# Activation biases as constants in the instruction, in a convolution, attention and scan kernel

## The edit

Each activation whose bias is 0 or the norm's epsilon takes the number itself as its bias. The tiles that held these numbers, and the GpSimd memsets that filled them, are gone, and semaphores that the last memset signalled are signalled by the memset before it. Scales given as tiles stay as they are, and so do biases that differ from channel to channel. The diff, cut to its core:

```diff
-            nc.gpsimd.memset(consts[:, 0:1], LN_EPS)
-            nc.gpsimd.memset(consts[:, 1:2], 0.0)
...
             def deviation(k):
                 act.wait_ge(var_ready, k.q + 1)
-                nc.scalar.activation(log_var[:], stat_ps[:], ACT.Ln, bias=consts[0:P, 0:1]).then_inc(ln_done, 1)
+                nc.scalar.activation(log_var[:], stat_ps[:], ACT.Ln, bias=LN_EPS).then_inc(ln_done, 1)
                 act.wait_ge(ln_done, k.q + 1)
-                nc.scalar.activation(stat_ps[:], log_var[:], ACT.Exp, scale=-0.5, bias=consts[0:P, 1:2]).then_inc(r_ready, 1)
+                nc.scalar.activation(stat_ps[:], log_var[:], ACT.Exp, scale=-0.5, bias=0.0).then_inc(r_ready, 1)
...
                 nc.scalar.activation(prod[n % PRODS][:], raw[k.p][:, 0, dy:dy + ROWS, dx:dx + WW], ACT.Identity,
-                                     scale=wdw[:, 0, t:t + 1], bias=consts[:, 1:2]).then_inc(prod_ready, 1)
+                                     scale=wdw[:, 0, t:t + 1], bias=0.0).then_inc(prod_ready, 1)
...
                 nc.scalar.activation(da_of(x, n), dt[x.n % DT_DEPTH][:], ACT.Exp, scale=a[:, x.tile, o:o + 1],
-                                     bias=zero[:, 0:1]).then_inc(da_ready, 1)
+                                     bias=0.0).then_inc(da_ready, 1)
...
             for i in range(BCS_DEPTH):
-                nc.gpsimd.memset(bcs[i][:], 0.0)
-            nc.gpsimd.memset(zero[:, 0:1], 0.0)
-            nc.gpsimd.memset(zero[:, 1:2], 1.0).then_inc(const_ready, 1)
+                last = nc.gpsimd.memset(bcs[i][:], 0.0)
+            last.then_inc(const_ready, 1)
...
-            nc.gpsimd.memset(mean_w[:], 1.0 / C)
-            nc.gpsimd.memset(consts[:, 0:1], LN_EPS)
-            nc.gpsimd.memset(consts[:, 1:2], 0.0).then_inc(w_ready, 1)
+            nc.gpsimd.memset(mean_w[:], 1.0 / C).then_inc(w_ready, 1)
```

More of the change, by code:

```diff
@@ L97, in __init__ @@
         self.wsa = sb("wsa", [P, 2, TAP_ROWS])
-        self.consts = sb("consts", [P, 2])
         self.zeros = sb("zeros", [LO, PLANES_SIZE // LO // ZERO_PARTS])
@@ L156, in attention_statistics @@
         head_conv = sb("head_conv", [P, 2, 3, C])
-        consts = sb("consts", [Q, 2])
         x_sum = sb("x_sum", [P, NPX])
@@ L362, in _ @@
             nc.gpsimd.memset(ahead.mean_w[:], 1.0 / C)
-            nc.gpsimd.memset(ahead.consts[:, 0:1], LN_EPS)
-            nc.gpsimd.memset(ahead.consts[:, 1:2], 0.0)
             for padded in ahead.raw_lo + ahead.raw_hi:
@@ L730, in end @@
                 act.wait_ge(fin_v, b * FIN_V + 6)
-                nc.scalar.activation(nqs[:], nq[:], ACT.Sqrt, bias=consts[0:P, 1:2])
-                nc.scalar.activation(nks[:], nk[:], ACT.Sqrt, bias=consts[0:P, 1:2]).then_inc(fin_s, 1)
+                nc.scalar.activation(nqs[:], nq[:], ACT.Sqrt, bias=0.0)
+                nc.scalar.activation(nks[:], nk[:], ACT.Sqrt, bias=0.0).then_inc(fin_s, 1)
                 nc.scalar.preload_act_table_set("natural_log_exp_and_others")
@@ L930, in attention_and_mlp @@
         w1_high, w1_low, w2_high, w2_low = ahead.w1_high, ahead.w1_low, ahead.w2_high, ahead.w2_low
-        wsa, consts, mt_lo, mt_hi, x1, wv = ahead.wsa, ahead.consts, ahead.mt_lo, ahead.mt_hi, ahead.x1, ahead.wv
+        wsa, mt_lo, mt_hi, x1, wv = ahead.wsa, ahead.mt_lo, ahead.mt_hi, ahead.x1, ahead.wv
         raw_lo, raw_hi = ahead.raw_lo, ahead.raw_hi
@@ L1255, in deviation @@
                 act.wait_ge(var_ready, k.q + 1)
-                nc.scalar.activation(log_var[:], stat_ps[:], ACT.Ln, bias=consts[:, 0:1]).then_inc(ln_done, 1)
+                nc.scalar.activation(log_var[:], stat_ps[:], ACT.Ln, bias=LN_EPS).then_inc(ln_done, 1)
                 act.wait_ge(ln_done, k.q + 1)
-                nc.scalar.activation(stat_ps[:], log_var[:], ACT.Exp, scale=-0.5, bias=consts[:, 1:2]).then_inc(r_ready, 1)
+                nc.scalar.activation(stat_ps[:], log_var[:], ACT.Exp, scale=-0.5, bias=0.0).then_inc(r_ready, 1)
             def split_xg_high(k):
@@ L1428, in gate_and_scan_inputs @@
         LO, HI, PAIR = 128, 64, 2 * ROWS
-        mean_w, consts, x2, raw_lo, raw_hi = ahead.mean_w, ahead.consts, ahead.x1, ahead.raw_lo, ahead.raw_hi
+        mean_w, x2, raw_lo, raw_hi = ahead.mean_w, ahead.x1, ahead.raw_lo, ahead.raw_hi
         ones, w_in, cw, cb, w_x = own_ahead.ones, own_ahead.w_in, own_ahead.cw, own_ahead.cb, own_ahead.w_x
@@ L2080, in selective_scans @@
         skip_sum = sb("skip_sum", [LANES, 2])
-        zero = sb("zero", [LANES, 2])
         bt = sb("bt", [LANES, BT_DEPTH, BY_POOL, UNIT])
@@ L2522, in start @@
                 act.wait_ge(a_capped, 1)
-                nc.scalar.activation(a[:], a_log[:], ACT.Exp, bias=zero[:, 0:1]).then_inc(a_exp, 1)
+                nc.scalar.activation(a[:], a_log[:], ACT.Exp, bias=0.0).then_inc(a_exp, 1)
                 act.wait_ge(a_ready, 1)
@@ L2696, in output_projection @@
         w_out = sb("w_out", [P, 2, C])
-        consts = sb("consts", [P, 2])
         DEEP = OUT_DEPTH
@@ L2888, in deviation @@
                 act.wait_ge(yr_done, k.q)
-                nc.scalar.activation(rstd[:, 0], stat_ps[1][:], ACT.Ln, bias=consts[:, 0:1]).then_inc(ln_done, 1)
+                nc.scalar.activation(rstd[:, 0], stat_ps[1][:], ACT.Ln, bias=LN_EPS).then_inc(ln_done, 1)
                 act.wait_ge(ln_done, k.q + 1)
-                nc.scalar.activation(rstd[:, 1], rstd[:, 0], ACT.Exp, scale=-0.5, bias=consts[:, 1:2]).then_inc(r_ready, 1)
+                nc.scalar.activation(rstd[:, 1], rstd[:, 0], ACT.Exp, scale=-0.5, bias=0.0).then_inc(r_ready, 1)
             def square(k):
```

## The program it belongs to

```python
def l0(x):                                  # attention and MLP
    x1 = layernorm(x, g1, b1)               # over channels, eps 1e-5
    qkv = conv3x3_depthwise(conv1x1(x1, w_qkv), w_dw)
    q, k, v = split(qkv, 3)
    attn = l2norm(q) @ l2norm(k).T * temp   # over all pixels, per head
    attn = softmax(conv2d(attn, w_head))
    x2 = x1 + conv1x1(attn @ v, w_proj)
    y = layernorm(x2, g2, b2)
    y = gelu(gelu(y @ w_fc1.T + b_fc1) @ w_fc2.T + b_fc2)
    return x2 + y * sigmoid(conv2d(y, w_sa, b_sa))

def l1(x):                                  # selective scans in 4 directions
    xn = layernorm(x, ln_w, ln_b)
    xc, z = split(in_proj_w @ xn, 2)
    xc = silu(conv3x3_depthwise(xc, conv_w) + conv_b)
    # per direction, along the pixels, 4 states:
    dt = softplus(dt_proj_w @ dts + dt_proj_b)
    h = exp(dt * A) * h + dt * Bv * u       # A = -exp(A_log)
    y = sum_over_states(h * Cv) + Ds * u
    y = layernorm(sum_over_directions(y), out_norm_w, out_norm_b)
    return x + out_proj_w @ (y * silu(z))
```

## Baseline

| what | us |
|---|---|
| timed executions | 3011.96 (median), 3007.03, 3117.73 |
| profiled execution, the span of its slowest core, which is its own time | 3010.4 |
| the spans of its 8 cores | 2991.2 to 3010.4 |

### Its profile

How to read it: one execution, slowest core, us unless ns; L and a number is a source line. 1 busy time by engine, 2 the same in 40 slices (tenths; PEclk the granted TensorE clock), 3 DMA queues, 4 the chain that set the end, 5 groups by cost and what they waited for, 6 DMA issues and landing times. The chain is left out here.

```text
span 3010.4 us, 32216 instructions; the slowest of 8 cores (2991.2 to 3010.4 us)
## 1 busy us (share of the span) xinstructions
PE 2466.6 (82%) x7876; PEld 1158.8 (38%) x7876; DVE 2572.7 (85%) x2735; ACT 2359.5 (78%) x3304; POOL 2214.9 (74%) x1527
## 2 busy tenths in 40 slices
PE   6999999699999978887748887776888777777868
PEld 3444554345555533332212222433123444443322
DVE  5989999888888627889858899999999898999968
ACT  3999999467777747887767888888888899999833
POOL 4988998455555545777736676998679999999953
PEclk9999999699999979998878999999999888899989
DMA  3242222044444334654345530002611333332257
GB/s 101 79 123 78 75 79 64 10 119 119 119 121 112 90 84 137 173 160 128 120 108 77 83 57 23 15 14 82 179 51 56 81 88 90 86 85 67 72 137 215
DMA packets 206375, 282.69 MB, mean 94 GB/s; under 512 B 47104, under 2 KB 94944, under 8 KB 204048
## 3 DMA queue, kind: packets, MB, share of 16 engines
q1 hardware_dynamic: 206192, 280.63, 36.3%
HBM read 173.69 MB, written 106.68 MB: 93 GB/s over the span
## 5 line engine op out<-in xcount | busy, mean ns | idle before, releaser
L2351 POOL TENSOR_TENSOR d_hc<-d_h,d_hc 128x512 f32<-128x512 f32 (+2 forms) x384 | 624.6, 1630 | 148.8 <-DVE d_h L2414 108.3
L2414 DVE TENSOR_TENSOR_SCAN d_h<-d_da,d_h,d_b_ps 128x512 f32<-128x512 f32 x495 | 611.3, 1267 | 15.0 <-issue 8.3
L2627 PE MATMUL d_y_ps<-d_hc,d_ident 128*128 128x256 f32 (+1 forms) x1280 | 495.9, 514 | 66.1 <-POOL d_hc L2351 65.3
L2482 ACT ACTIVATE d_da<-d_dt,d_zero,d_a 128x512 f32<-128x512 f32 x512 | 382.5, 805 | 0.4
L395 POOL TENSOR_TENSOR a_qk<-a_qk,a_prod 128x512 f32<-128x512 f32 x264 | 335.3, 1270 | 48.3 <-ACT a_prod L670 29.3
L2396 DVE TENSOR_TENSOR d_b_ps<-d_b_ps,d_du 128x1024 f32<-128x1024 f32 (+1 forms) x272 | 311.6, 1146 | 30.4 <-POOL d_du L2326 16.1
L2627 PEld LDWEIGHTS d_y_ps<-d_hc,d_ident 128*128 128x128 f32 x1280 | 244.7, 206 | 221.7 <-issue 130.9
L445 DVE SCALAR_TENSOR_TENSOR a_both_acc<-a_raw,a_wdw,a_both_acc 128x512 f32<-128x512 f32 x462 | 309.6, 746 | 0.0
L794 PE MATMUL a_qkv_ps<-a_x,a_wqkv 96*128 96x512 f32 (+1 forms) x640 | 309.2, 608 | 0.1
L2493 ACT COPY d_hc<-d_c_ps 128x512 f32<-128x512 f32 (+2 forms) x320 | 239.7, 749 | 80.7 <-PE d_c_ps L2587 79.1
L2326 POOL TENSOR_TENSOR d_du<-d_dt,d_u 128x512 f32<-128x512 f32 x176 | 248.5, 1412 | 50.9 <-ACT d_dt L2472 30.2
(11 more groups left out here) (265 smaller groups left out, 5648.7 us busy)
## 6 DMA issues: line engine op xcount, KB each, us to landing
d_bt<-dts_turned SPq DMA_DIRECT2D x64, 512.0 KB, 5.0
h_x<-x SPq DMA_DIRECT2D x64, 384.0 KB, 5.1
a_x_in<-in_x SPq DMA_DIRECT2D x32, 384.0 KB, 3.5
x<-a_x SPq DMA_DIRECT2D x32, 384.0 KB, 3.0
v<-a_v_raw SPq DMA_DIRECT2D x32, 384.0 KB, 4.0
x<-b_x SPq DMA_DIRECT2D x32, 384.0 KB, 3.3
y<-b_y SPq DMA_DIRECT2D x32, 384.0 KB, 3.2
n_y<-y SPq DMA_DIRECT2D x32, 384.0 KB
```

What stands on the lines that cost most here:

```text
L2351: nc.gpsimd.tensor_tensor(c, states, c, ALU.mult).then_inc(hc_ready, 1)
L2414: nc.vector.tensor_tensor_scan(x.run(h[x.p][:, n]), x.run(da_of(x, n)), x.run(bt_of(x)[:, n - x.by_dve] if by_pool else b_ps[:, n]), initi ...
L2482: nc.scalar.activation(da_of(x, n), dt[x.n % DT_DEPTH][:], ACT.Exp, scale=a[:, x.tile, o:o + 1], bias=zero[:, 0:1]).then_inc(da_ready, 1)
L2627: last = nc.tensor.matmul(out, ident[:], hc_of(x)[:, state], start=(state == 0 and not (x.o and x.columns)), stop=(state == STATES - 1))
```

## Forecast, written ahead of the run

It took ScalarE as busiest in the attention stage, with other engines close, and GpSimd as pacing the late scans. Gains of 17, 5, 1 and 1 us sum to 24 us, giving 2988 us, range 2964 to 3011 us.

## On the chip

Run time went down by 1.1%.

The changed kernel takes 2975.86 us (median), the kernel before 3011.96 us. The ratio is 0.9887, with a 95% interval of 0.987 to 0.9904: 34 us less. The ratio leaves out executions in which one half of the chip ran at a lower clock (3117.73 and 3138.36 us before, 3137.27 us after), and the two medians, 36 us apart, do not.

What follows compares the result with a forecast made beforehand.

Steps and rivals of the forecast that it cites:

- The price of the tile: ScalarE activations reading SBUF: a bias tile costs some 80 to 90 ns each, from 1062 ns without and 1142 ns with one.
- The gate stage got no term: Gate stage: the prediction listed no gain for it in its sum of 24 us.
- The MLP gains nothing: MLP stage: no gain from the change, stated without a reason.
- The attention stage: Attention stage: ScalarE sheds 0.85 us a chunk, 27 us over 32 chunks; other engines take part, so 17 us counted.
- the late ones: Late scans: GpSimd busy 359 of 377 us, waiting little for ScalarE; 5 us counted of the 18 it idles.
- The earlier ones: Earlier scans: ScalarE mostly waits for TensorE, so 1 us of gain.
- GpSimd sets the pace: Late scans: GpSimd, busy 359 of 377 us against ScalarE's 351, limits them; 5 us of gain.
- The last stage and the memsets: Chain of the last stage and the absent memsets: 1 us of gain together.
- The rival: ScalarE running ahead: SBUF access contention and lower TensorE clock give 3020 us; no own chance, slower by over 2% got 2%.

## Looking back

### Why the prediction was right or wrong

The prediction said 2988 us, from 24 us of gain, and a range of 2964 to 3011 us. Measured were 2975.86 us, inside the range: the direction was right and the gain, 34 us, some 40% larger. That the time landed near is in part luck: the attention stage was given 8 us too much, while the MLP and the gate stage, given nothing, brought 14 us.

**The main cause.** A bias tile costs ScalarE 91 to 95 ns in each activation (decay 805 to 711 ns, product 813 to 718 ns, the norms' exponential 688 to 597 ns), and a stage gains it where the activation lies in the round of waits that sets its pace: the chain in which one engine waits for the next until the following chunk can start. With the biases of the decays, of the products and of the norms' pairs changed each alone, the kernel took 0.9965, 0.9981 and 0.9947 of the time before, which adds up to the whole change. With all biases changed but the tiles and their memsets kept, it was 0.9899, as good as the change itself: neither the place of tiles nor the memsets did it. With operands put back into the gate stage's logarithm and exponential, that stage returned to its old 425.1 us from 416.4 us, and its chunks to their 13.28 and 13.19 us; with as many put into other activations of that stage, its chunks kept 13.09 and 13.01 us.

**The price of the tile: right.** The prediction read 80 to 90 ns from a square without a tile (1062 ns) and a Silu with one (1142 ns), both of 1,024 elements; it was 91 to 95 ns. The Trainium skill, "ScalarE: Activation LUTs", section "What ACT_TABLE_LOAD costs", gives about 93 ns for each per-partition operand, and the trace agrees with its 91 to 95 ns.

**The gate stage got no term: wrong, 9.1 us.** The prediction passed it over, and none of its engines was busy all the time there. But its norm is a chain through four engines, square, sum, matmul, logarithm, exponential, multiplication, and the next chunk's mean comes only after that: before the change TensorE's matmul for it waited 1.05 us for VectorE's multiplication. ScalarE's timeline of core 0 before:

```profile
1312.14 0.68 ACT L1753 ACTIVATE c_log_var<-c_stat_ps,h_consts 96x512 f32<-96x512 f32 x1
1312.86 0.69 ACT L1755 ACTIVATE c_stat_ps<-c_log_var,h_consts 96x512 f32<-96x512 f32 x1
...
1325.42 0.68 ACT L1753 ACTIVATE c_log_var<-c_stat_ps,h_consts 96x512 f32<-96x512 f32 x1
```

and VectorE's, which waits for the pair:

```profile
1313.58 1.22 DVE L1707 TENSOR_TENSOR c_xg<-c_xn,c_stat_ps 96x1024 f32<-96x1024 f32 x1 [1.66 <-ACT c_stat_ps L1755]
...
1326.85 1.22 DVE L1707 TENSOR_TENSOR c_xg<-c_xn,c_stat_ps 96x1024 f32<-96x1024 f32 x1 [2.26 <-ACT c_stat_ps L1755]
```

After:

```profile
1304.73 0.59 ACT L1747 ACTIVATE c_log_var<-c_stat_ps 96x512 f32<-96x512 f32 x1
1305.35 0.60 ACT L1749 ACTIVATE c_stat_ps<-c_log_var 96x512 f32<-96x512 f32 x1
...
1317.81 0.59 ACT L1747 ACTIVATE c_log_var<-c_stat_ps 96x512 f32<-96x512 f32 x1 [1.37 <-PE c_stat_ps L1896]
```

```profile
1305.98 1.22 DVE L1701 TENSOR_TENSOR c_xg<-c_xn,c_stat_ps 96x1024 f32<-96x1024 f32 x1 [2.08 <-ACT c_stat_ps L1749]
```

From the start of the logarithm to VectorE's start it is 1.44 us before (1312.14 to 1313.58 us) and 1.25 us after (1304.73 to 1305.98 us), and the round went from 13.28 to 13.08 us. Two operands in 32 chunks are 5.8 us; the other 3 us came in single chunks whose order of waits moved, most of them down and some up (on core 0 one of 14.89 us became 13.01 us, and one of 12.21 us 12.95 us), and no run says more of them. With the norms' pairs alone the stage had its full 9.5 us.

**The MLP gains nothing: wrong, 5.1 us.** The prediction gave the step no reason; the description of the kernel had TensorE busy nearly all the time there, and it was, 74.59 of 75 us from 828 to 903 us. TensorE waited in each chunk all the same, for an activation that ScalarE makes after the norm's pair; the weight-load row before those matmuls shows 0.52 us before and 0.37 us after. A chunk went from 14.81 to 14.65 us, and 32 times 0.16 us is the 5.1 us. With an operand put back into the logarithm alone the wait was 0.39 to 0.44 us and a chunk 14.73 us, half of the gain gone; with one put into the first output activation instead, the wait kept 0.36 to 0.37 us, though a chunk took 14.69 us.

**The attention stage: mechanism right, size too large, 9.2 us instead of 17.** The prediction took ScalarE's saving as 0.85 us a chunk (it was 0.95 us) of a chunk of 16.1 us (15.72 us), and gave it two thirds of its worth. GpSimd waited 0.80 us a chunk for the fourth product, and of the ten changed activations only six stand between the square and the end of that product; they shortened the wait by 0.57 us. Then the round closes another way: GpSimd pauses 0.34 us instead of 0.11 us for the square, which waits for TensorE's mean and VectorE's centring, and the change doesn't touch these. A chunk fell by 0.36 us, from 15.72 to 15.36 us; with the products alone it was 15.54 us, with the norms' pairs alone 15.56 us. The stage's 9.2 us are less than 32 times 0.36 us, as the first four chunks gained little, and one chunk in the middle took 2.8 us more on core 0 and 2.4 us more on core 3.

**The scans: the late ones right, 5.4 us where 5 were forecast.** The earlier ones were given 1 us; their first 32 pairs of units took 2.9 us less and the next 19 pairs 1.8 us more, both within the spread of the cores, and the last 8 pairs took 1.6 us less. After the first 51 pairs, 28 pairs took 368.9 us before and 363.5 us after (medians over the cores), so 13.18 and 12.98 us each; with the decays alone changed they took 364.0 us. Eight decays a pair are 0.74 us less on ScalarE, and its pairs do come at 12.3 to 12.5 us, until, mostly, every fifth takes 15 us. ScalarE in such a pair after the change, core 5:

```profile
2560.01 0.69 ACT L2464 ACTIVATE d_dt<-d_raw_ps,d_dt_bias 128x512 f32<-128x512 f32 x1 [0.97 <-PE d_raw_ps L2565]
...
2562.14 0.37 ACT L2490 COPY d_y<-d_y_ps 128x256 f32<-128x256 f32 x1 [0.97 <-PE d_y_ps L2619]
2563.64 0.69 ACT L2464 ACTIVATE d_dt<-d_raw_ps,d_dt_bias 128x512 f32<-128x512 f32 x1 [1.12 <-PE d_raw_ps L2565]
```

and GpSimd at the same time:

```profile
2557.32 1.52 POOL L2318 TENSOR_TENSOR d_du<-d_dt,d_u 128x512 f32<-128x512 f32 x1
2558.99 2.35 POOL L2324 TENSOR_TENSOR d_bt<-d_bt,d_du 128x1024 f32<-128x1024 f32 x1
2561.29 2.50 POOL L2343 TENSOR_TENSOR d_hc<-d_h,d_hc 128x512 f32<-128x512 f32 x2
2563.74 1.53 POOL L2318 TENSOR_TENSOR d_du<-d_dt,d_u 128x512 f32<-128x512 f32 x1
```

GpSimd works without a gap, 6.42 us for a unit (2557.32 to 2563.74 us), 12.85 us for a pair. ScalarE runs ahead for four pairs and is stopped in the fifth, where it waits three times for TensorE, whose granted clock fell to its lower level in that pair (0.54 for 7 us). GpSimd did not wait meanwhile. Over 20 such pairs of core 5 GpSimd was busy 253.46 of 264.0 us before and 251.64 of 259.0 us after: it idles 3 us less, and only 7.4 us are left to gain. The prediction's "GpSimd sets the pace" was the right step.

**The last stage and the memsets: small, as forecast.** The prediction gave them 1 us. The last stage fell by 0.5 us, and with the memsets kept no stage was longer than after the change by more than 0.2 us.

**The rival didn't come.** More contention or a lower clock of TensorE should have given the gain back, at 3020 us. The mean granted clock of the slowest core was 0.930 before and 0.934 after, and GpSimd's and VectorE's largest groups kept their times (1630 and 1633 ns for the same mix of shapes, 1267 ns both).

### What to carry to other kernels

An operand's nanoseconds count by the place of the instruction, not by how many there are: 112 pairs of logarithm and exponential brought 16 us, some 70 ns for each activation, and 704 decays 10 us, some 15 ns for each. Look for short activations in series between engines, in stages too where no engine is full, and where TensorE seems full read the waits of its weight loads before giving the stage nothing. In a stage with several nearly full engines, follow the next wait in the round before counting a saving: of the 0.95 us that ScalarE shed in a chunk of the attention stage 0.36 us arrived, and of 0.74 us in a late pair of scans 0.20 us, as GpSimd was busy 97% of the time there.

### What the runs showed of the hardware

In the late scans after the change, in the pair in which ScalarE is stopped, TensorE's granted clock fell. TensorE in the timeline of core 5:

```profile
2549.76 1.13 PE L2619 MATMUL d_y_ps<-d_hc,d_ident 128*128 128x256 f32 x4 [0.45 <-POOL d_hc L2343]
...
2554.26 0.39 PE L2579 MATMUL d_c_ps<-d_bcs,d_sel 128*128 128x256 bf16 x2 [1.72 <-ACT d_hc L2485]
...
2556.19 2.08 PE L2619 MATMUL d_y_ps<-d_hc,d_ident 128*128 128x256 f32 x4 [0.90 <-POOL d_hc L2343]
```

and the busy times by stretch of the same core:

```profile
2540.00:2556.00 16.00, 11.37 (x40) 6.50 (x40) 15.43 (x14) 14.71 (x25) 15.71 (x10) 0.88 0.42 104
2556.00:2563.00 7.00, 6.81 (x15) 4.09 (x16) 4.54 (x5) 4.56 (x7) 6.86 (x6) 0.54 0.08 27
2563.00:2570.00 7.00, 4.58 (x21) 2.92 (x20) 6.61 (x6) 5.91 (x10) 6.40 (x5) 0.94 0.57 131
```

After waits of 1.72 and 0.90 us the clock was 0.54 for 7 us, near its lower level of 1.2 GHz, and a group of four matmuls took 2.08 us instead of 1.13 us. ScalarE's three waits in this pair, 0.97, 0.97 and 1.12 us, are for matmuls of this stretch. No run shows what brought the clock down. GpSimd was busy 6.86 of these 7 us, so in this stretch the slower TensorE cost the pace of the scans little.
